# Expert stage: the inner layer of 176 split 128 + 48, the 48 rows of two tiles multiplied side by side

### What is the reference?

```python
h = jax.nn.silu(jnp.einsum('th,eih->tei', x, experts_w1))   # H = 256, inner layer I = 176
y = jnp.einsum('tei,ehi->teh', h, experts_w2)
routed_out = jnp.einsum('teh,te->th', y, combine)           # combine is nonzero for 6 experts of a token
```

### What was edited?

The hidden layer is turned in a piece of 128 and a piece of 48, the latter at partitions 0 to 47 for even tiles and 64 to 111 for odd tiles. `down` multiplies the 128 rows alone. After every second tile, `down_rest` multiplies the 48 rows of both tiles, one on partitions 0 to 47 and one on 64 to 111, into the two banks. The weights of the odd tile's 48 rows are copied by VectorE to partitions 64 to 111 of a buffer of their own. The scaled copies of two results (`keep_y`) follow each other after every second tile, the turned hidden layer has four buffers where it had two, and the weight load of `w2` is in two pieces.

```diff
-        w2 = sb("p5_w2", [EK, WB, 2 * H])
+        w2 = sb("p5_w2", [128, WB, 2 * H])
+        rest = sb("p5_rest", [128, 2, H])
...
-        hh = sb("p5_h", [128, 2, EI])
-        hT = sb("p5_hT", [EK, 2, 2 * TILE])
+        hh = sb("p5_h", [128, 2, 2 * 128])
+        hT = sb("p5_hT", [128, WIDE, 2 * TILE])
...
-                sp.dma_start(w2[:, bass.ds(e % WB, 1), :].rearrange("p a b -> p (a b)"),
-                             dram["w2"][bass.ds(e, 1)].rearrange("a p b -> (a p) b")).then_inc(s["w_loaded"], 16)
+                sp.dma_start(w2[:, bass.ds(e % WB, 1), 0:H].rearrange("p a b -> p (a b)"),
+                             dram["w2"][bass.ds(e, 1), 0:128].rearrange("a p b -> (a p) b")).then_inc(s["w_loaded"], 16)
+                sp.dma_start(w2[0:ER, bass.ds(e % WB, 1), H:].rearrange("p a b -> p (a b)"),
+                             dram["w2"][bass.ds(e, 1), 128:EI].rearrange("a p b -> (a p) b")).then_inc(s["w_loaded"], 16)
...
-                for k in range(2):
-                    last = nc.tensor.transpose(ps_t[q % 2][0:EK, k * TILE:(k + 1) * TILE], hh[:, q % 2, k * EK:(k + 1) * EK],
+                for k, begin in enumerate((0, 64 if q % 2 else 128)):
+                    last = nc.tensor.transpose(ps_t[q % 2][:, k * TILE:(k + 1) * TILE], hh[:, q % 2, begin:begin + 128],
                                                c["ident"][:])
...
             def down(n, q, buffer):
                 pe.wait_ge(s["hT"], done(n))
                 pe.wait_ge(s["y_kept"], done(n, 2))
-                for k in range(2):
-                    last = nc.tensor.matmul(ps_y[q % 2][:, 0:H], hT[:, q % 2, k * TILE:(k + 1) * TILE],
-                                            w2[:, bass.ds(buffer, 1), k * H:(k + 1) * H].rearrange("p a b -> p (a b)"),
-                                            start=(k == 0), stop=(k == 1))
-                last.then_inc(s["y"], 1)
+                nc.tensor.matmul(ps_y[q % 2][:, 0:H], hT[:, q, 0:TILE],
+                                 w2[:, bass.ds(buffer, 1), 0:H].rearrange("p a b -> p (a b)"), start=True, stop=False)
+
+            def down_rest(pair, q, buffer):
+
+                pe.wait_ge(s["rest_kept"], done(pair))
+                nc.tensor.matmul(ps_y[0][:, 0:H], hT[0:ER, q - 1, TILE:],
+                                 w2[0:ER, bass.ds(buffer, 1), H:].rearrange("p a b -> p (a b)"),
+                                 start=False, stop=True).then_inc(s["y"], 1)
+                nc.tensor.matmul(ps_y[1][:, 0:H], hT[64:64 + ER, q, TILE:], rest[64:64 + ER, q // 2, :],
+                                 start=False, stop=True).then_inc(s["y"], 1)
...
                     down(n, q, buffer)
+                    if q % 2:
+                        down_rest(2 * it + q // 2, q, buffer_of_first)
+                    buffer_of_first = buffer
...
+            def keep_rest(n, q):
+
+                buffer = expert_of(dve, n + 2)[1]
+                dve.wait_ge(s["h"], done(n))
+                dve.wait_ge(s["y"], done(n, WIDE))
+                nc.vector.tensor_copy(rest[64:64 + ER, q // 2], w2[0:ER, bass.ds(buffer, 1), H:].rearrange("p a b -> p (a b)"))\
+                    .then_inc(s["rest_kept"], 1)
...
-                    pick(n + 3, (q + 3) % WIDE)
+                    if q % 2 == 0:
+                        pick(n + 3, (q + 3) % WIDE)
                     silu(n + 2, (q + 2) % WIDE)
+                    if q % 2:
+                        keep_rest(n + 2, (q + 2) % WIDE)
+                        pick(n + 3, (q + 3) % WIDE)
                     targets(n, q, it)
...
-                act.wait_ge(s["y"], done(n, 2))
-                nc.scalar.activation(hT[:, q % 2], ps_t[q % 2][0:EK, 0:2 * TILE], ACT.Copy).then_inc(s["hT"], 1)
+                act.wait_ge(s["y"], done(n, WIDE))
+                nc.scalar.activation(hT[:, q], ps_t[q % 2][:, 0:2 * TILE], ACT.Copy).then_inc(s["hT"], 1)
+
+            def keep_y(n, q, it):
+                act.wait_ge(s["y"], done(n))
+                act.wait_ge(y_scattered[q], 16 * it + 16)
+                nc.scalar.activation(ys[:, q], ps_y[q % 2][:, 0:H], ACT.Identity, scale=weight[:, q]).then_inc(s["y_kept"], 1)
...
-                    act.wait_ge(s["y"], done(n))
-                    act.wait_ge(y_scattered[q], 16 * it + 16)
-                    nc.scalar.activation(ys[:, q], ps_y[q % 2][:, 0:H], ACT.Identity, scale=weight[:, q]).then_inc(s["y_kept"], 1)
+                    if q % 2:
+                        keep_y(n - 1, q - 1, it)
+                        keep_y(n, q, it)
```

More of the change, by code:

```diff
@@ L27 @@
 NE, EI, TOPK = 64, 176, 6
-EK = EI // 2
+ER = EI - 128
 SI = 2 * EI
@@ L1490, in experts @@
     names = ("w_loaded x_loaded0 x_loaded1 x_loaded2 x_loaded3 turned xT h tanh silu h_turned hT y y_kept "
-             "target weight target_kept targets pool_passed act_passed")
+             "rest_kept target weight target_kept targets pool_passed act_passed")
     with loop_semaphores(nc, names) as s, ExitStack() as ctx:
@@ L1527, in load @@
                 sp.wait_ge(s["h"], freed + LEAD)
-                sp.wait_ge(s["w_loaded"], 32 * e + LEAD)
+                sp.wait_ge(s["w_loaded"], 48 * e + LEAD)
                 sp.dma_start(w1[:, bass.ds(e % WB, 1), :].rearrange("p a b -> p (a b)"),
@@ L1539, in _ @@
                 load(e)
-            sp.wait_ge(s["w_loaded"], 32 * NE + LEAD)
+            sp.wait_ge(s["w_loaded"], 48 * NE + LEAD)
         @block.gpsimd
@@ L1574, in up @@
                 buffer = e % WB
-                pe.wait_ge(s["w_loaded"], 32 * e + 32 + LEAD)
+                pe.wait_ge(s["w_loaded"], 48 * e + 48 + LEAD)
                 pe.wait_ge(s["xT"], done(n))
@@ L1649, in silu @@
                 dve.wait_ge(s["h_turned"], done(n, 2))
-                nc.vector.scalar_tensor_tensor(hh[:, q % 2], th[:, q % 2], 1.0, ps_h[q % 2][:, 0:EI], ALU.add, ALU.mult)\
+                nc.vector.scalar_tensor_tensor(hh[:, q % 2, 0:EI], th[:, q % 2], 1.0, ps_h[q % 2][:, 0:EI], ALU.add, ALU.mult)\
                     .then_inc(s["silu"], 1)
+            def keep_rest(n, q):
[4 more added lines that the diff above has]
+                    .then_inc(s["rest_kept"], 1)
+            nc.vector.memset(hh[:, :, EI:], 0.0)
             keep_xT(0, 0)
@@ L1660, in _ @@
             silu(1, 1)
+            keep_rest(1, 1)
             with dve.Fori(0, rounds(dve)) as it:
@@ L1935 @@
     w1 = np.asarray(L0_ffn_experts_w1).transpose(0, 2, 1).reshape(NE, KH, 128, EI).transpose(0, 2, 1, 3)
-    w2 = np.asarray(L0_ffn_experts_w2).transpose(0, 2, 1).reshape(NE, 2, EK, H).transpose(0, 2, 1, 3)
-    big = {"x": tiles, "w1": w1.reshape(NE, 128, KH * EI), "w2": w2.reshape(NE, EK, 2 * H)}
+    w2 = np.asarray(L0_ffn_experts_w2).transpose(0, 2, 1)
+    big = {"x": tiles, "w1": w1.reshape(NE, 128, KH * EI), "w2": w2}
     big = {n: np.ascontiguousarray(a) for n, a in big.items()}
```

### What does the profiler show before the change?

How to read it: one execution, slowest core, us unless ns; L and a number is a source line. 1 busy time by engine, 2 the same in 40 slices (tenths; PEclk the granted TensorE clock), 3 DMA queues, 4 the chain that set the end, 5 groups by cost and what they waited for, 6 DMA issues and landing times. The chain is left out here.

```text
span 1666.4 us, 43072 instructions
## 1 busy us (share of the span) xinstructions
PE 1398.7 (84%) x11690; PEld 1104.3 (66%) x11691; DVE 1089.8 (65%) x4493; ACT 783.3 (47%) x2158; POOL 502.0 (30%) x520
## 2 busy tenths in 40 slices
PE   4748999999999999936867760399999999999797
PEld 3626777777777777634445440388888888888686
DVE  3325888888888888847788882266666666666022
ACT  3535767767767767612422310155554454555011
POOL 6200000000000000013577776444444444444000
PEclk8677999999999999967978885699999999999899
DMA  4213334334334334311232332455565555664685
GB/s 148 87 23 106 108 111 148 109 108 151 110 108 136 125 107 132 129 41 54 86 126 101 109 110 82 149 183 182 178 183 182 181 180 176 186 184 143 222 303 194
DMA packets 126310, 228.33 MB, mean 137 GB/s; under 512 B 38194, under 2 KB 83892, under 8 KB 126132
## 3 DMA queue, kind: packets, MB, share of 16 engines
q1 hardware_dynamic: 69488, 132.92, 25.0%
q0 software_dynamic: 20352, 57.37, 9.4%
q10 hardware_dynamic: 36420, 37.44, 8.0%
HBM read 102.21 MB, written 125.44 MB: 137 GB/s over the span
## 5 line engine op out<-in xcount | busy, mean ns | idle before, releaser
L1547 POOL DMA_INDIRECT y_rows<-p_y,p_to x228 | 218.1, 957 | 260.2 <-ACT p_y L1706 145.5
L1597 PE MATMUL p_y<-p_w,p_hT 88*128 x912 | 234.7, 379 | 0.0
L727 POOL TENSOR_TENSOR small<-small,c_minus_half 128x1 f32<-128x1 f32 x32 | 31.3, 979 | 633.3 <-DVE small L840 633.3
L1341 POOL DMA_INDIRECT x_rows<-row,scatter_to x192 | 188.7, 983 | 99.9 <-issue 56.5
L1680 ACT ACTIVATE p_th<-p_h 128x176 f32<-128x176 f32 x230 | 72.9, 317 | 299.4 <-DVE p_picked L1634 189.6
L1579 PE MATMUL p_h<-p_w,p_xT 128*128 x920 | 190.2, 330 | 10.5 <-issue 4.3
L676 ACT ACTIVATE xbd<-xdt 32x128 f32<-32x128 f32 x512 | 157.1, 307 | 39.5 <-DVE xdt L787 33.9
L741 DVE SCALAR_TENSOR_TENSOR acc<-xw,c_conv_w,acc 128x128 f32<-128x128 f32 x480 | 142.9, 348 | 33.6 <-ACT acc L643 29.1
L1650 DVE SCALAR_TENSOR_TENSOR p_h<-p_th,p_h 128x176 f32<-128x176 f32 x230 | 77.7, 338 | 131.3 <-ACT p_th L1680 130.8
L1597 PEld LDWEIGHTS p_y<-p_w,p_hT 88*128 88x128 f32 x912 | 154.9, 190 | 12.4
L1579 PEld LDWEIGHTS p_h<-p_w,p_xT 128*128 128x128 f32 x920 | 138.2, 190 | 35.9 <-issue 29.5
(11 more groups left out here) (250 smaller groups left out, 2846.5 us busy)
## 6 DMA issues: line engine op xcount, KB each, us to landing
x_rows<-fill SPq DMA_DIRECT2D x128, 479.5 KB, 5.2
p_xe<-x_rows ACTq DMA_DIRECT2D x234, 137.0 KB
p_y<-y_rows SPq DMA_DIRECT2D x32, 768.0 KB, 5.3
p_w<-in_w SPq DMA_DIRECT2D x128, 176.0 KB
p_x<-in_x SPq DMA_DIRECT2D x16, 512.0 KB, 3.7
xin<-in_x SPq DMA_DIRECT2D x32, 128.0 KB, 2.1
out<-p_res ACTq DMA_DIRECT2D x8, 512.0 KB, 3.2
y_rows<-p_y,p_to POOLq DMA_INDIRECT x228
```

The source lines that it names most:

```text
L1341: nc.gpsimd.indirect_dma_start(tok["x_rows"], bass.IndirectOffsetOnAxis(ap=tok["scatter_to"][:, r, t, k:k + 1], axis=0), tok["row"][:, r, ...
L1547: pool.indirect_dma_start(y_rows, bass.IndirectOffsetOnAxis(ap=to[:, q], axis=0), ys[:, q], None)\
L1597: last = nc.tensor.matmul(ps_y[q % 2][:, 0:H], hT[:, q % 2, k * TILE:(k + 1) * TILE], w2[:, bass.ds(buffer, 1), k * H:(k + 1) * H].rearran ...
```

### How long did it take before?

| | before |
|---|---|
| median of 3 runs | 1669.63 us |
| the profiled execution: its time, its span | 1668.24 us, 1666.4 us |
| granted TensorE clock over the span, from 1100 to 1500 us | 0.909, 1.00 |
| tiles scattered in the expert stage | 228 |
| busy from 1300 to 1400 us: TensorE, VectorE, ScalarE, GpSimd | 98.22, 61.91, 50.16, 46.23 us |
| share of the DMA engines from 1100 to 1500 us | 0.58 to 0.60 |

### What was expected?

The prediction took TensorE to bound the expert stage. Saving about 0.33 us in each of 114 pairs gives 38 us, less some 6 us for gaps and the first and last tiles: 1638 us, range 1623 to 1658 us.

### Did it help?

Slower: a run takes 5.4% more time than it did.

The change made the kernel slower: 1759.42 us, the median of 4 runs (1758.55 to 1762.05), beside 1669.89 us before on the same chip. The ratio is 1.0536, 95% interval 1.0521 to 1.0552. Two later executions, one of the kernel before (1918.12 us, granted clock 0.73) and one of a variant (2129.66 us, clock 0.64), were disturbed and are left out of the ratios.

What follows compares the result with a forecast made beforehand.

Steps and rivals of the forecast that it cites:

- TensorE bounds the expert stage: Expert stage: TensorE is the limit, busy 98.22 us in 100; a tile without a gap takes 1.90 us.
- The four instructions on half the rows cost 0.53 us, the pair saves 0.33 us.: Second product, per pair of tiles: four overlapping 256-column instructions take 0.53 us, estimated from the scan stage; about 0.33 us saved.
- All of it on the path: Expert stage: the whole saving of about 0.33 us a pair shortens the kernel, 38 us over 114 pairs.
- the rest fits under the shorter period: Other engines' work, including VectorE's added copy and register load per pair, fits within about 1.9 us a tile.
- The two evictions follow each other behind 1.0 us of TensorE's work.: A pair's two result copies, about 0.95 us, run behind 1.0 us of TensorE work that doesn't need the banks.
- The strongest way to the other side: Paired evictions and later scatters delay the next `down`, 0.47 us a pair: about 1686 us; chance of slower 0.08.

Runs made afterwards that it cites:

- the order alone: The kernel before with VectorE's choice of targets and weights put behind the SiLU in odd rounds and nothing else: 1697.00 us, ratio 1.0151.

### Why was the prediction wrong?

The forecast was 1638 us, 31 us faster; the kernel takes 1759.4 us, 90 us slower.

**The main cause.** In odd rounds VectorE now does SiLU of tile n+2, then a copy of 48 rows of weights with a register load, and only then the choice of targets and weights for tile n+3. ScalarE waits for this choice before it loads rows, and its tanh of n+3 stands behind the load in its stream. So the copy entered a loop through two engines: SiLU, copy, choice, load of rows, tanh, next load, next tanh, SiLU. In the trace after it is 4.91 us long in the mean, the period of a pair, which was 4.13 us. TensorE's instruction stream stood until the end of a SiLU for 0.39 us a tile where it was 0.11. VectorE's part of the change alone (copy, and choice behind it), on the kernel before, took 1766.1 us beside 1671.4 us, the whole loss; with the copy there moved behind the choice it took 1709.9 us. Moving ScalarE's load of rows behind tanh, with the whole change in place, took 1718.8 us where the change took 1759.4 us.

**"TensorE bounds the expert stage"**, from 98.22 us busy in 100. Half right. Its matmuls need 1.90 us of a tile's 2.07 us, but its instruction stream (a register load of 0.30 us a tile, arithmetic on addresses, waits) needs about 1.9 us as well. By that, shorter matmuls could hardly have brought a tile below it without a shorter stream; no run tested this by itself. The busy share hides the stream, since register instructions aren't counted. And what kept a tile at 2.07 us was mostly a wait: the stream stood until the end of a SiLU for 0.11 us a tile already. A later SiLU is therefore paid for at once: the choice behind the SiLU in odd rounds, and nothing else, made that 0.22 us and took 1697.0 us beside 1670.7 us.

**"The four instructions on half the rows cost 0.53 us, the pair saves 0.33 us."** The overlap was real, both matmuls start within 0.01 us, but the term was mis-sized. The four held TensorE for 0.63 us, and the 128-row product ahead of them for 0.60 instead of 0.43 us. The matmuls of a pair went from 1.73 to 1.66 us: 0.07 us saved, 8 us in 114 pairs, not 38. The forecast halved the 1.06 us of four instructions of 512 columns, but at 256 columns they took more than half, and its row from the scan stage began at the first 52-row matmul, so that the entry into this form was not in it. Of the 0.16 us at the entry (0.596 against 0.434 us) 0.09 us are the step into the 48-row form, 0.31 us where it is 0.22 us without; it stands alike in all pairs. The other 0.07 us come in the first instruction of that product, behind the wait for the SiLU, and are gone where TensorE doesn't wait there, with the load of rows behind tanh. The Trainium skill, page "TensorEngine Tiling (Array Packing)", section "Key Properties", says that changing the tiling mode drains the engine; the 0.09 us at the entry agrees.

**"All of it on the path", "the rest fits under the shorter period".** This is the step that turned the sign. VectorE's addition was held against its busy share, 61.91 in 100, as if it needed room and not a place. The copy itself is 0.29 us, but it starts 1.00 us after the SiLU, for the register load and its arithmetic, and in that time the choice waits. What mattered was not how idle the engine was but which loop the new work stood in.

**"The two evictions follow each other behind 1.0 us of TensorE's work."** Pairing them cost 4 us where each tile's result was complete in its own round (1701.0 beside 1697.0 us with the order alone, each on its own chip, and hardly beyond the spread of the runs). With the 48-row products only at the end of a pair it is another matter: with the copy taken out of the change the kernel still took 1739.0 us, and VectorE's choice waited for an eviction 85 times in 400 us, 58.6 us together. This second limit lies just below the first, which is why removing the copy gave back only 20 us. The costs don't add. And TensorE meets the bank sooner than the forecast had it: not the matmul alone waits for the eviction but the instruction stream, which runs ahead of the matmuls and has the next register load still to do (with the load of rows behind tanh it went on behind an eviction at 1298.55, and the matmul of that `down` started at 1298.80). In the change it stood until the end of an eviction in 41 of 147 tiles, 0.08 us a tile.

**"The strongest way to the other side"** was that an eviction stands open, 1686 us. The side was the one that came, at a chance of 0.08, but the mechanism was the second in line. One eviction open in every pair was forecast, 0.47 us; measured were 0.16 us a pair in the change. With the load of rows behind tanh, which takes the first loop away, it was 0.33 us a pair, 38 us in 114 pairs, and the kernel took 1718.8 us.

**What stays open.** With the load of rows behind tanh, 47 us of loss remain. The trace puts 38 us of them to the wait for evictions and most of the rest to late turned rows; that is read from what ended just before TensorE's stream went on, and no run takes the pairing away from that kernel. With the copy behind the choice, 39 us remain, most of them in longer register loads of TensorE, and what makes those longer is open.

### What carries over to other kernels?

Before a small piece of work goes to an engine with room, follow what stands behind it in that engine's stream to the engine that waits for it, and close the loop back: where it is the longest, its length over one round is the period, whatever the busy shares say. Where instructions take their addresses from registers, sum the instruction stream of the bottleneck engine beside its data work; a saving in one is worth little beyond the other. And price matmuls side by side from the group ahead of them to the group behind, at the width in question.

### What did the runs show of the hardware?

- Two matmuls on 48 rows, on partitions 0 and 64, start within 0.01 us of each other, yet each pair of instructions of 256 columns took 0.32 us, where one instruction of 256 columns on the full array took 0.215 us. The step into this form took 0.09 us more than between full matmuls.
- A register load from SBUF took 0.30 us on TensorE and on VectorE (medians of 303 and 306 ns). With VectorE doing one in every second round, behind all its other work, TensorE's own grew from a median of 303 ns to 420 ns, the longest from 553 to 837 ns; with the change as it is, the median stayed at 303 ns. They need not meet to be long: 109 of 162 loads of TensorE overlapped with no load of another engine and still had a median of 374 ns. What lengthens them is open.
